# A Mamba block on one core: another order of GpSimd's program within a step

### Which function is being tuned?

```python
ada = silu(c) @ ada_w.T + ada_b; shift, scale, gate = split(ada, 3)
xn = layernorm(x) * (1 + scale) + shift
x_in, z = split(xn @ in_proj_w.T, 2)
u = silu(causal_depthwise_conv(x_in, conv_w) + conv_b)        # 4 taps
dt_r, B, C = split(u @ x_proj_w.T, [64, 80])
dt = softplus(dt_r @ dt_proj_w.T + dt_proj_b);  A = -exp(A_log)
# for each position t:
h = h * exp(dt_t[:, :, None] * A) + (dt_t * u_t)[:, :, None] * B_t[:, None, :]
y = einsum('bdn,bn->bd', h, C_t)
y = (y + u * D_param) * silu(z)
out = x + gate * (y @ out_proj_w.T)
```

### What was edited?

In GpSimd's step the half input term (`third_input_term`) goes from behind the fourth C product to ahead of the third, and `make_xdt` from behind the seventh C product to ahead of it. Nothing else is changed.

```diff
                 item(g, par, m, 0, last_input_term, 0)
                 item(g, par, m, 0, weight_states, 0)
-                for i in (1, 2, 3):
+                item(g, par, m, 0, weight_states, 1)
+                item(g, par, m, 0, third_input_term)
+                for i in (2, 3):
                     item(g, par, m, 0, weight_states, i)
-                item(g, par, m, 0, third_input_term)
                 item(g, par, m, 0, last_input_term, 1)
-                for i in (4, 5, 6):
+                for i in (4, 5):
                     item(g, par, m, 0, weight_states, i)
                 item(g, par, m, 2, make_xdt)
+                item(g, par, m, 0, weight_states, 6)
```

### What did one profiled run look like?

The page is one execution under the profiler, slowest core; times in us unless marked ns, Lnnn a source line. Parts: engine busy times, 40 slices in busy tenths (PEclk is TensorE's granted clock), DMA queues, the critical chain, the costliest instruction groups (busy, mean ns, idle before and its releaser), DMA issues.

```text
span 3625.4 us, 63634 instructions
## 1 busy us (share of the span) xinstructions
PE 2995.0 (83%) x19452; PEld 1934.9 (53%) x19452; DVE 3360.8 (93%) x2581; ACT 2935.2 (81%) x6460; POOL 3305.9 (91%) x1669
## 2 busy tenths in 40 slices
PE   6678888888888888888888888888888888888876
PEld 3445555555555555555555555555555555555544
DVE  0599999999999999999999999999999999999996
ACT  4788888888888888888888888888888888878774
POOL 0599999999999999999999999999999999989996
PEclk8789999999999899999989999999999999999988
DMA  7555555555655555655555555555555555555431
GB/s 223 160 172 165 173 170 170 163 175 167 178 160 173 174 161 173 178 160 174 172 167 168 176 162 177 171 163 177 164 173 175 164 166 173 171 155 174 144 114 58
DMA packets 277564, 601.38 MB, mean 166 GB/s; under 512 B 27025, under 2 KB 93841, under 8 KB 277234
## 3 DMA queue, kind: packets, MB, share of 16 engines
q1 hardware_dynamic: 277234, 597.27, 55.0%
HBM read 477.89 MB, written 119.28 MB: 165 GB/s over the span
## 4 chain that ended last, share of the span: by engine, by line
POOL 51%; issue 33%; DVE 8%; PE 3%; ACT 1%; DMA 1%; POOLq 1%; SPq 0%; DVEq 0%; ACTq 0%
POOL h L1051 34%; POOL dbu L1060 9%; POOL dbu_third L1069 4%; POOL dtx L1076 4%; DVE h L942 3%; DVE ps_dbu L932 2%; DVE h L963 2%; DVE h L975 1%; POOLq L245 1%; PE ps_sum L542 1%; DMA xs_rows<-xs 1%; DMA xsh<-xs_rows 0%; PE ps_in L461 0%; PE ps_zo L554 0%; PE ps_in L488 0%
## 5 line engine op out<-in xcount | busy, mean ns | idle before, releaser
L1051 POOL TENSOR_TENSOR h<-h,c_bc 128x1024 f32<-128x1024 f32 x1024 | 2400.3, 2360 | 171.6 <-DVE h L963 100.7
L773 ACT ACTIVATE dec<-rep,a_neg 128x256 f32<-128x256 f32 x2816 | 1192.9, 496 | 226.2 <-DVE h L942 224.9
L942 DVE TENSOR_TENSOR_SCAN h<-dec,ps_dbu 128x1024 f32<-128x1024 f32 x512 | 1169.4, 2284 | 42.9 <-ACT dec L773 1.4
L542 PE MATMUL ps_sum<-h,fold 128*32 128x256 f32 x8192 | 694.2, 412 | 558.2 <-POOL h L1051 557.2
L932 DVE TENSOR_TENSOR ps_dbu<-rep,ps_b 128x1024 f32<-128x1024 f32 (+1 forms) x768 | 875.4, 1140 | 30.7 <-DVE h L975 0.5
L542 PEld LDWEIGHTS ps_sum<-h,fold 128*32 128x32 f32 x8192 | 165.6, 111 | 941.0 <-POOL h L1051 784.7
L525 PE MATMUL ps_zo<-xz,w_in 128*128 128x256 f32 x2048 | 643.6, 469 | 1.3 <-issue 1.3
L1060 POOL TENSOR_TENSOR dbu<-rep,b_bc 128x1024 f32<-128x1024 f32 x256 | 605.3, 2364 | 0.0
L802 ACT ACTIVATE ps_dbu<-rep,a_neg 128x256 f32<-128x256 f32 x1024 | 447.0, 468 | 193.7 <-DVE h L963 162.7
L975 DVE TENSOR_TENSOR_SCAN h<-ps_dbu,dbu 128x512 f32<-128x512 f32 x512 | 593.8, 1201 | 7.5 <-ACT ps_dbu L802 6.7
L525 PEld LDWEIGHTS ps_zo<-xz,w_in 128*128 128x128 f32 x2048 | 456.6, 234 | 186.7 <-issue 115.1
(11 more groups left out here) (92 smaller groups left out, 2631.7 us busy)
## 6 DMA issues: line engine op xcount, KB each, us to landing
rep<-dtx_rows SPq DMA_DIRECT2D x512, 512.0 KB, 4.7
dtx_rows<-dtx SPq DMA_DIRECT2D x512, 128.0 KB
xs_rows<-xs SPq DMA_DIRECT2D x128, 262.0 KB, 2.3
xsh<-xs_rows SPq DMA_DIRECT2D x128, 262.0 KB, 3.5
xsh<-xs_rows SPq DMA_DIRECT2D x128, 261.5 KB, 4.3
xsh<-xs_rows SPq DMA_DIRECT2D x128, 261.0 KB, 5.1
xsh<-xs_rows SPq DMA_DIRECT2D x128, 260.5 KB, 5.8
x_ln<-x SPq DMA_DIRECT2D x32, 512.0 KB, 6.2
```

The costliest lines, as they stand in the source:

```text
L542: last = nc.tensor.matmul(ps_y[j * CB:(j + 1) * CB, a * T:(a + 1) * T], fold[:, :], h[:, i % NH, j, :], start=False, stop=(n == QN - 1))
L773: last = nc.scalar.activation(dec[:, n, j, :], rep[:, k, 0, j, :], ACT.Exp, scale=a_neg[:, 2 * m + k, j, n:n + 1])
L942: v.tensor_tensor_scan(h[:, n, :, :].rearrange("p c t -> p (c t)"), dec[:, n, :, :].rearrange("p c t -> p (c t)"), ps_dbu[:, :], 0.0, ALU. ...
L1051: nc.gpsimd.tensor_tensor(hb, hb, c_bc[:, par, n, :][:, None, :].to_broadcast([P, NB, T]), ALU.mult).then_inc(s_hc, 1)
```

### What were the times without the change?

| what | before |
|---|---|
| median of 3 executions | 3632.36 us |
| profiled execution: its time / its span | 3627.26 us / 3625.4 us |
| VectorE (DVE) busy | 3360.8 us, 93% |
| GpSimd (POOL) busy | 3305.9 us, 91% |
| TensorE (PE) busy | 2995.0 us, 83% |
| ScalarE (ACT) busy | 2935.2 us, 81% |
| GpSimd, one C product (L1051) | 2360 ns, 1024 of them |
| GpSimd, one half input term (L1069) | 1268 ns, 128 of them |
| GpSimd, one dt times u (L1076) | 1277 ns, 128 of them |
| GpSimd idle before the third C product, step at 1806 us | 0.57 us, until VectorE's scan L963 |

### What did the forecast say?

VectorE was taken to set the pace, with 26.81 us a step as floor. Removing 61 waits at 0.31 us gave 19 us, less 2 us: 3632.4 − 17 = 3615 us, 3609 to 3627 us in 8 of 10 cases.

### Did it help?

The kernel now needs 0.76% less time.

| what | before | after |
|---|---|---|
| median of 6 executions each, side by side | 3630.57 us | 3602.36 us |
| ratio, 95% interval | | 0.9924 [0.9911, 0.9937] |
| profiled execution: its time / its span | 3627.26 / 3625.4 us | 3602.41 / 3600.6 us |
| DVE / POOL busy | 3360.8 / 3305.9 us | 3350.8 / 3308.2 us |
| mean distance of two silu(z) multiplies (127 of them) | 27.03 us | 26.82 us |

The kernel became 28 us faster. The last line is worked out from the timeline of VectorE: the 128 multiplies start from 161.98 to 3595.10 us before and from 162.87 to 3568.97 us after. So the steps alone hold 3433.12 − 3406.10 = 27.0 us of the difference; what lies before the first and after the last multiply took 2.2 us more.

A forecast was written before the change was run, and what follows sets the result against it.

The forecast's parts named there:

- main mechanism: VectorE's product with silu(z) waits for TensorE's last sum, and that for GpSimd's eighth C product: 62 waits, 17.5 us.
- the sum: 62 waits less the last: 61 × 0.31 = 19 us, less 2 us; 3632.4 − 17 = 3615 us.
- steps with another cause of delay: Steps delayed by something other than the silu(z) multiply's wait; 2 us were taken off the saving for them.
- The price of 0.31 us a step: Distance of two silu(z) multiplies on VectorE: 27.12 us with the wait, 26.81 us without.
- The half input term fills an idle of 0.57 us before the third C product, so GpSimd arrives earlier there too: On GpSimd, the moved half input term uses 0.57 us of idle time; no separate saving was given.
- Even where the seventh starts 0.4 to 0.5 us later, the eighth ends some 0.8 us sooner: GpSimd's C products: the eighth's gain of 0.8 us exceeds the 0.2 us waited in the steady steps.
- Nothing lies below 26.81 us a step: No work is added or removed, so VectorE's steps cannot get shorter than 26.81 us.
- The rival: Third and fourth C products 0.7 us later delay VectorE through TensorE's queue: 32 × 0.7 = 22 us; slower by over 0.2%: 0.04.

### Why was the prediction right in its main mechanism and too small in its size?

**Main cause.** In each step GpSimd computed dt times u (1.29 us) between its seventh and eighth C product, and the product's sum was what VectorE, the engine that sets the pace, waited for before its multiply by silu(z). With dt times u ahead of the seventh product, the eighth is done 2.33 us ahead of that multiply instead of 0.88, the waits fall from 62 (17.5 us) to the one at the end of the program (3.3 us), and the steps shorten from 27.03 to 26.82 us: 127 × 0.213 = 27.0 us. The control: with the half input term moved but dt times u left in its old place, the kernel took 3630.98 us beside 3630.68 us before, with 63 waits. All of the gain hangs on this move. That dt times u itself is ready earlier plays no part: both traces list a single wait for its copy through DRAM, of 1.4 us before and 0.7 us after.

**The forecast was 17 us saved (3615 us); 28 us were measured (3602.4 us), outside the range of 3609 to 3627 us.** The step that failed is the sum: it counted only the multiply's own waits, 61 of them at 0.31 us = 19 us, and took 2 us off for steps with another cause of delay, as if those would stay. They shortened as well, by 6.6 us:

- The stretch from the second input term to the multiply, added up over the steps, became 20.4 us shorter, against the 19 reckoned. The price of 0.31 us a step was right: 0.21 us of listed wait and some 0.1 us because the multiply, when it does not wait, starts before the instruction ahead of it has ended. The Trainium skill (VectorE: DVE Perf Modes, "The DRAIN you can't avoid") states that a next instruction that is not held starts earlier. The trace agrees for an instruction that a semaphore does not hold: the multiply at 1809.40 us starts 0.09 us before the input term ahead of it (1808.26 us, 1.23 us long) has ended.
- The other 27.0 − 20.4 = 6.6 us were saved elsewhere in the step. Some 5.2 us of them lie where VectorE's scans of the third and fourth units (a step has two halves of four units) started late, by about 0.1 us at a time in about one step of four, in waits mostly too short to be listed. One step near the end, in which VectorE waited 0.47 and 0.54 us for ScalarE, holds 1.4 of the 6.6 us by itself. These late scans fit a second path from the eighth product, through TensorE's transposes, which stand behind the eighth sum, to ScalarE: its wait for them fell from 78.4 to 42.1 us with the change. When the transposes were put ahead of the eighth sum, in a kernel that kept GpSimd's old order and had the multiply one scan later, that wait fell from 78.6 to 38.8 us and the kernel took 5.4 us less. But what it shortened was VectorE's stretch from the third to the fourth unit's scan in a step's first half (6.0 us), and with the change that stretch became only 1.4 us shorter; in the second half the scans became later, by 2.9 us, where the change made them earlier. So the path exists, but that it carries the rest of the 6.6 us was not shown.
- 27.0 us less the 2.2 us lost outside the steps are the 24.8 us between the two profiled executions' spans; the medians differ by 28.2 us, with an interval of 23 to 32 us. So some of the miss against 17 us is scatter of the medians, and about 8 us are the reckoning. Another 2 us of the distance to 3615 us are the starting point: the forecast began at 3632.4 us, and beside the change the kernel before took 3630.6 us.

**"The half input term fills an idle of 0.57 us before the third C product, so GpSimd arrives earlier there too"** was right but was given no price of its own. Alone it is worth nothing: GpSimd then waits at the seventh product for the scan (136.7 us in all instead of 37.6). Together with the other move it is worth 8 us: with dt times u moved alone the kernel took 3610.8 us. Dt times u (1.29 us) is longer than the 0.27 us that GpSimd idled ahead of the seventh product, so alone it makes the seventh start 0.9 us later, and the eighth is done 1.4 us ahead of the multiply and not 2.3; the time gained by the half input term takes that delay away. The smaller margin is lost where TensorE is late: in five steps of the loop its granted clock fell (to 0.61 in the one shown), the sum of the eighth product came some 0.9 us late and the step took 27.8 us; two steps outside the loop took 1.1 and 2.4 us more than with both moves. These seven hold 8.4 of the 9.5 us by which the steps of the two traces differ.

**"Even where the seventh starts 0.4 to 0.5 us later, the eighth ends some 0.8 us sooner"** was right in direction. It was 1.45 us, since the seventh does not start later: it starts 7.00 us ahead of the multiply as before. So the whole of dt times u, 1.29 us, and the wait of 0.16 us behind it are gained. With dt times u moved alone the seventh does start 0.9 us later, and the eighth ends 0.5 us sooner.

**"Nothing lies below 26.81 us a step"** held in the steady loop: 92 of the 127 distances are 26.80 to 26.82 us. Outside the loop it did not: 19 distances are 26.66 to 26.76 us. Five were that short before, and most of the others were 26.9 to 27.0 us.

**The rival, that the third and fourth products would come 0.7 us later and that this would pass through TensorE's queue (3637 us),** did not happen. The third product starts 6.68 us after the multiply with the change as before it. The half input term takes 1.28 us there; GpSimd had idled 0.57 us of it, and the rest is there because the eighth product of the step before now ends 1.45 us sooner. The kernel with the half input term moved alone took the same time as before, within 0.1%.

**What the attempt to price the multiply's wait showed.** Moved one scan later in VectorE's program, with GpSimd as before, the multiply waited no more, yet the kernel gained only 7 us. The new place costs 0.08 us in every undisturbed step (26.89 against 26.81 us), and the multiply's own reader, TensorE, waits for it. On top of the change the same edit made the kernel 59 us slower (3661.7 us): TensorE's wait for the multiply rose from 15.4 to 204.7 us, and behind one such wait of 2.69 us the granted clock fell to 0.50 and eight matmuls took 3.35 instead of 1.99 us. ScalarE and then VectorE waited for the late TensorE. A wait of VectorE can be removed from either side; here only the side of the late producer is free.

### What carries over to other kernels?

When the pacing engine waits 0.2 us for a helper that is itself 91% busy, look at what the helper does between the event that frees its last input and the result that is awaited: work for two steps ahead belongs in front of that event. Look also at whether it fits there: here 1.29 us of work met an idle time of 0.27 us, so this move alone gave 20 us, and the 28 us came only with a second move that gained time further ahead. Price a wait by the distance of equal instructions in steps with and without it, and add up the whole step, not the listed waits alone: short ones are not listed, and here most of them went too. Two moves on one engine may not add: here they gave 0 and 20 us alone and 28 together.

### What did the runs show of the hardware that was not expected?

With dt times u moved alone, an idle time of TensorE of 1.67 us was followed by a granted clock of 0.74 and then 0.61. In all five steps of the loop in which the multiply waited, the clock fell and the eight matmuls of the x projection took 2.68 to 2.98 us instead of 1.89. But five other steps of the same loop have the same idle time of 1.67 us in the same place, and there the clock stayed at 1.00 and the eight took 1.89 us. So one idle time of this length does not foretell the clock; with 0.94 us in that place (both moves) it never fell there. At the lower level a pair of 128x128 matmuls took 0.64 instead of 0.39 us. A clock that falls for one stretch of a few us made the in-order queue some 1 us late, and that was more than the slack of a step when the eighth product was done 1.4 us ahead of the multiply. What the chip needs to see before it changes the clock was not tested.
